# Four layers on sixteen graphs: wider sums of squares, and one projection block placed earlier

## The diff under test

The column of ones is dropped. The sum of squares is now the product with 128 columns of the tile `warm`, which is full of 0.5, into a whole bank, 128 equal columns per block; VectorE reads the first column of each block and divides by 0.5 x 512. On TensorE, `project0(1, 1)` now stands ahead of `transpose_rest(1)`.

```diff
+WARM = 0.5
...
-        ones = sb("ones", [P, 1])
...
                     pe.wait_ge(sqsum, a(s))
-                    if first and s == 0:
-                        pe.wait_ge(ones_sb, 1)
                     if s:
                         pe.wait_ge(ssq_sb, a(0))
                     for i in range(NB):
-                        last = mm(bank[4][:, 2 * i:2 * i + 1], sqT[s][:, 0, i * P:(i + 1) * P], ones[:, :],
+                        last = mm(bank[4][:, i * P:(i + 1) * P], sqT[s][:, 0, i * P:(i + 1) * P], warm[:, 0:P],
                                   start=True, stop=True)
...
                 if one:
                     project0(1, 0)
+                if one:
+                    project0(1, 1)
                 if two_:
                     transpose_rest(1)
-                if one:
-                    project0(1, 1)
...
-            V.memset(warm[:, :], 0.5).then_inc(warm_sb, 1)
-            V.memset(ones[:, :], 1.0).then_inc(ones_sb, 1)
+            V.memset(warm[:, :], WARM).then_inc(warm_sb, 1)
...
-                    V.tensor_scalar(ssq[s][:, :], bank[4][:, 0:2 * NB].rearrange("p (k o) -> p k o", o=2)[:, :, 0],
-                                    1.0 / HID, RMS_EPS, ALU.mult, ALU.add).then_inc(ssq_sb, 1)
+                    V.tensor_scalar(ssq[s][:, :], blocks(bank[4][:, :])[:, :, 0],
+                                    1.0 / (WARM * HID), RMS_EPS, ALU.mult, ALU.add).then_inc(ssq_sb, 1)
```

More of the change, by code:

```diff
@@ L267, in build @@
         warm_sb = sem("warm_sb")
-        ones_sb = sem("ones_sb")
         setup_dve = sem("setup_dve")
```

## The program it belongs to

```python
# x: (16, 512, 128), adj: (16, 512, 512); all shapes fp32
# layer 0
agg = eps * x + adj @ x
h = agg @ W1 + b1                                   # (512, 512) for one graph
h = h * rsqrt(mean(square(h), axis=-1) + 1e-6) * rms_weight
x = layernorm(x + silu(h) @ W2 + b2)
# layer 1
x = layernorm(x + d_norm(adj) @ (x @ Wl1) + bl1)
# layer 2: acts on nodes 0..24 of each graph (five groups of joints), two
# graph convolutions with hidden width 256, fused by softmax weights
x = layernorm(x + joints(x, adj))
# layer 3: xn = layernorm(x) * gamma + beta
x = layernorm(x + softplus(xn @ W_self + (I - A_norm) @ xn @ W_neigh))
```

## Baseline

| what | value |
|---|---|
| time, median of 3 runs | 501.54 us (500.67 to 503.69) |
| the profiled execution | 500.9 us, span 498.9 us |
| TensorE busy (PE) | 467.2 us, 94% |
| weight loads (PEld) | 377.0 us, 76% |
| VectorE busy | 360.6 us, 72% |
| ScalarE busy | 224.7 us, 45% |
| GpSimd busy | 290.4 us, 58% |
| mean granted TensorE clock, whole span | 0.966 |
| the same, 180 to 240 us, 240 to 300 us, 300 to 360 us, 360 to 420 us | 1.00, 0.94, 0.99, 0.95 |
| the same, 245 to 249 us and 361 to 365 us | 0.50, 0.50 |
| the same, 466 to 476 us | 0.50 |

### One profiled run, no edit

One profiled execution on the slowest core, in us unless ns is written; L12 is line 12 of the kernel. 1 busy time (PEld: TensorE's weight loads), 2 busy tenths in 40 slices (PEclk: granted clock), 3 DMA queues, 4 the chain that ended last, 5 costly groups with the idle time before them and its releaser, 6 DMA issues.

```text
span 498.9 us, 8519 instructions
## 1 busy us (share of the span) xinstructions
PE 467.2 (94%) x3016; PEld 377.0 (76%) x3016; DVE 360.6 (72%) x1198; ACT 224.7 (45%) x421; POOL 290.4 (58%) x402
## 2 busy tenths in 40 slices
PE   8987999999999999999999999999999999997891
PEld 5665768967798769967689668978689686894791
DVE  2678639787796778787586778977577867975566
ACT  3443475344832566334652557334744348503011
POOL 1263658466964488365755578554864558645522
PEclk9999999999999999999799999999889999999687
DMA  7660004100160004200150001500024001000002
GB/s 244 173 212 2 1 2 155 57 1 0 44 212 1 0 11 152 94 1 1 43 195 17 1 0 49 206 1 1 28 90 138 0 2 44 0 2 1 0 23 63
DMA packets 32752, 28.29 MB, mean 57 GB/s; under 512 B 4041, under 2 KB 24774, under 8 KB 32710
## 3 DMA queue, kind: packets, MB, share of 16 engines
q1 hardware_dynamic: 32710, 27.75, 17.2%
HBM read 23.55 MB, written 4.19 MB: 56 GB/s over the span
## 4 chain that ended last, share of the span: by engine, by line
PE 73%; DVE 11%; ACT 8%; issue 3%; DMA 2%; POOL 2%; SPq 0%; POOLq 0%; DVEq 0%; ACTq 0%
PE bank L641 11%; PE bank L499 10%; PE bank L517 8%; PE bank L584 6%; PE bank L550 6%; PE bank L492 5%; PE bank L757 4%; PE bank L776 4%; ACT hT L902 3%; ACT sqT L904 3%; PE bank L653 3%; PE bank L525 3%; PE bank L561 3%; PE bank L534 3%; DVE x L1129 3%
## 5 line engine op out<-in xcount | busy, mean ns | idle before, releaser
L584 PE MATMUL bank<-w,hT 128*128 128x128 f32 x512 | 66.1, 277 | 2.4 <-ACT hT L949 2.4
L550 PE MATMUL bank<-aggT,w 128*128 128x512 f32 x128 | 64.4, 628 | 0.0
L499 PE MATMUL bank<-adjT,x1s 128*128 128x512 f32 (+2 forms) x144 | 61.3, 547 | 3.1 <-DVE x1s L1313 3.1
L584 PEld LDWEIGHTS bank<-w,hT 128*128 128x128 f32 x512 | 60.8, 192 | 3.0 <-ACT hT L949 3.0
L641 PE MATMUL bank<-vs,adjT 128*128 128x128 f32 x512 | 61.3, 275 | 0.0
L641 PEld LDWEIGHTS bank<-vs,adjT 128*128 128x128 f32 x512 | 59.3, 192 | 0.0
L949 ACT ACTIVATE hT<-hT,rmsc 128x512 f32<-128x512 f32 x64 | 42.7, 713 | 34.5 <-DVE hT L1124 34.3
L877 ACT ACTIVATE adjT<-bank 128x512 f32<-128x512 f32 x64 | 38.0, 596 | 39.5 <-PE bank L492 39.5
L902 ACT ACTIVATE hT<-bank,b1c 128x512 f32<-128x512 f32 x56 | 39.9, 712 | 23.3 <-PE bank L550 23.3
L1561 POOL TENSOR_TENSOR x1b<-x,bl 128x512 f32<-128x512 f32 x16 | 27.9, 1743 | 36.8 <-DVE x L1308 36.8
L517 PE MATMUL bank<-adjT,xin 128*128 128x384 f32 (+2 forms) x192 | 48.1, 381 | 0.0
(11 more groups left out here) (147 smaller groups left out, 945.4 us busy)
## 6 DMA issues: line engine op xcount, KB each, us to landing
adjn_both<-adj SPq DMA_DIRECT2D x15, 1024.0 KB, 7.8
xin<-x SPq DMA_DIRECT2D x16, 256.0 KB, 7.8
out<-yout SPq DMA_DIRECT2D x16, 256.0 KB, 2.6
adjn_both<-adj SPq DMA_DIRECT2D x2, 512.0 KB, 5.2
gw<-L_gnn_W SPq DMA_DIRECT2D x1, 640.0 KB
gw<-L_gnn_W SPq DMA_DIRECT2D x5, 128.0 KB
w<-L_gnn_W SPq DMA_DIRECT2D x2, 256.0 KB, 5.5
con<-shape_constants SPq DMA_DIRECT2D x1, 268.5 KB, 9.1
```

Of the source, the lines that this page charges most:

```text
L499: last = mm(bank[3 + s][:, lo * P:hi * P], x1s[r][s][:, j, :], adjT[r][s][:, j, lo * P:hi * P], start=(j == 0), stop=(j == NB - 1))
L550: mm(hidden_bank(s, k)[:, :], w1[:, k * P:(k + 1) * P], aggT[s][:, :], start=True, stop=True).then_inc(hid_ps, 1)
L584: last = mm(b[:, i * P:(i + 1) * P], hT[s][:, k, i * P:(i + 1) * P], w2[:, k, :], start=(k == 0 and i == 0), stop=(k == HB - 1 and i == NB ...
```

## Forecast, written ahead of the run

TensorE, 94% busy, was taken to bound the stretch. From 501.5 us, 6.6 for the clock and 2 for the order came off and 0.5 for columns was added: 493.4, or 496.7 with one fall left; predicted 494.0, range 491.5 to 499.5.

## On the chip

Change in run time: -1.6%.

The kernel after takes 493.88 us (median of 4 runs, 493.67 to 494.98), against 502.62 us before (4 runs, 500.67 to 504.74). The ratio is 0.984, with a 95% interval of 0.980 to 0.988. The mean granted clock of TensorE differs from run to run (0.947 to 0.970 in 19 later runs of the kernel before), and the times with it; the ratios leave out runs over 1.5% above a kernel's fastest, the medians and ranges do not.

A forecast was written before the change was run, and what follows sets the result against it.

The forecast's parts named there:

- the clock: From graph convolution's first product to second projection, clock falls in two of seven pairs, 3.3 us each; both go, 6.6 us.
- Close to the edge: A graph convolution stretch whose clock falls in only two of seven pairs is near the limit, so both falls should go.
- The order: Moved projection block fills TensorE's 0.7 us wait per pair; the values' bank leaves about 0.3 us a pair, 2 us.
- The columns' own cost: Sums of squares, 128 records: at most 26 ns more each, mostly overlapped, 0 to 1 us; 0.5 us in the sum.
- The path to the other side: Falls don't depend on added columns, or shorter period brings two more, 6.6 us: 506.1 us; slower by over 1%: 0.04.

## Looking back

### Why the prediction was right, and which of its terms were off

The forecast was 494.0 us, and 493.88 us was measured. The kernel got faster because TensorE's clock no longer falls to half in two of the seven steady pairs: that is 6.6 of the 7.2 us between the two profiles. This main cause was foreseen. The gain of the new order was put too high, and that the total came out within 0.2 us is in part luck.

**Main cause: the clock. Right, and shown.** The prediction said that TensorE's clock falls to its 1.2 GHz level in two of the seven steady pairs, in the stretch of narrow products of the graph convolution, at 3.3 us each, and that real columns in the first sum of squares, which stands in that stretch, would stop both falls. After the change the granted clock is 1.00 in all seven pairs, and the same stretch takes 8.84 us where it took 12.14; 6.6 of the 7.2 us between the two profiles lie there. With the 128 columns alone, in the old order, the kernel took 494.5 us with no fall in a steady pair, and with the new order alone 505.2 us (median of ten runs) with four falls in the profile. With the columns in the first sum of a pair alone it took 494.3 us, with as many in the second sum, 8.6 us later, 500.3 us. So it is the columns that stream between the narrow products, at that place, that are worth the time. The Trainium skill (TensorE: Matmul & The Clock Gate, Part 1: The HAM clock gate) says that the default state is throttled and activity releases the throttle, and its table has two levels, 1.2 and 2.4 GHz. The window of 245 to 249 us before the change shows 0.50, the one at the same place after it 1.00, which agrees with the two levels; no run here shows the default state. TensorE was busy 4.00 of 4.00 us in the windows in which its clock fell, so the busy share didn't show the fall.

**Close to the edge: borne out as far as few runs can.** The prediction argued that a stretch that falls in two pairs of seven must be near the edge. With 8 columns in place of 128, two of four runs took 504 to 505 us at mean clocks of 0.95 and two took 491 and 496 us; with 64 columns all four stayed under 495 us. Before the change, 19 runs spread from 498.8 to 508.5 us, at mean clocks from 0.970 down to 0.947. Falls in steady pairs are counted only in the profiled runs, and a part of such a spread lies elsewhere: the first steady graph convolution began at 68.78 us in the profile with 64 columns and at 73.53 us in that with 128 in the first sum alone, and the ending took 81.22 us with the columns alone against 82.43 us after the change. The Trainium skill (TensorE: Matmul & The Clock Gate, Part 1: The HAM clock gate) says that the chip's activity window runs freely and doesn't reset when a kernel starts, which fits falls that come and go from run to run; no run here could set that phase.

**The order: direction right, size too large.** The prediction gave the earlier projection block 0.3 us a pair, 2 us in all: it fills the 0.7 us in which TensorE waited for graph 0's residual, and the products with W_neigh behind it (the values) then wait for their bank. Both happened: a wait of 4.8 us went and one of 3.1 us came. The pair got 0.18 us shorter, in both widths (56.59 to 56.42 us, 56.68 to 56.50 us), 1.3 us in seven pairs. The step that failed is taking the earlier start of the values as the gain. From the graph convolution's first product to the start of the values it was 201.77 - 183.60 = 18.17 us before and 201.27 - 183.27 = 18.00 after, though the wider sums cost 0.09 us of it; with the wide sums in the old order it was 203.21 - 184.95 = 18.26, so the order won 0.26 us there. But the values then took 202.68 - 201.27 = 1.41 us to the next products in place of 203.11 - 201.77 = 1.34: behind the new wait their first record took 347 ns, the others 275. Why the first one is longer isn't shown; its weight load began 0.03 us ahead of it, before the change 0.11 us.

**The columns' own cost: right in size.** 0.5 us was allowed. It is 0.09 us a pair, 0.6 us, and all of it comes from the second sum: with 128 columns in the first sum only the pair took 56.40 us, with them in the second only 56.49. A record of one column took 249 ns, one of 128 columns 283. The first sum with one column took 185.70 - 184.78 = 0.92 us to the next products, with its weight loads busy for all of it; with 128 it took 185.45 - 184.45 = 1.00 us, and the stretch around it was no longer for that (8.83 us both times).

**Where luck came in.** The sum started from 501.5 us, the median of three runs, while the profile that it was read from took 500.9 us. The sum came to 493.4 us, and 494 was taken, beside 496.7 should one fall stay; none did. These two excesses, 0.6 us each, more than made up for the 0.7 us too much for the order. A fourth run of the kernel before (504.74 us) then moved its median to 502.62, so the medians lie 8.7 us apart and the profiles 7.2. In 19 and 7 further runs its median was 501.70 and 500.99 us: the smaller difference is the better measure of the change.

**The path to the other side.** That the falls have nothing to do with the added columns, or only with the shift of the pairs, was the strongest counter-case, at 506 us. The columns alone removed them, so the first half is refuted. The order alone gave a median of 505.2 us and four falls in its profile, so a shorter pair can meet more falls than two; the ten runs (495.4 to 510.9 us) don't show that it does so on average.

### What to carry to other kernels

Where TensorE is busy throughout and still one stretch takes longer in some repetitions than in others, compare the same stretch of two repetitions by start times and look at the granted clock, not the busy share. A product with 128x128 weights and one moving column took almost no longer with 128 (0.09 us in a pair of 56.5), and at the right place the added columns can hold the clock: here 128 in place of one, worth 3.3 us per fall avoided, and in four runs 64 did as well. Place them in the narrow stretch itself, as the same columns 8.6 us later did not do it.

### What was not expected

- The order alone saved 0.18 us a pair at full clock and still gave a median of 505.2 us beside 501.7 us before, with falls in every second pair in its profile. Why they came there, and whether they do in most runs, wasn't settled: with 8 columns in the same order the pair has the same length (56.41 and 56.42 us), and the profiled run has no fall.
- One profile doesn't tell 8 columns from 128: the one with 8 has no fall in its steady pairs, and only the spread of four runs (491.0 to 505.3 us) speaks against it.
- The added columns don't keep the clock up everywhere. In the first step, with 128 columns in the first sum alone, it fell to half. From the transposes of the joints' adjacency (`ahatT`) there to the first steady graph convolution it took 73.53 - 30.85 = 42.68 us, against 70.26 - 30.32 = 39.94 us in the kernel after, which had no such fall. The same window of these two:

```profile
35.00:40.00 5.00, 5.00 (x25) 5.00 (x25) 0.69 (x3) 0.30 (x1) 2.24 (x2) 0.50 0.00 0
```

```profile
35.00:40.00 5.00, 4.18 (x34) 3.67 (x33) 3.65 (x14) 1.33 (x2) 2.12 (x4) 1.00 0.01 2
```

- Behind the last steady pair the profiles run the same products, yet the clock fell once more after than before. The windows of after and of before, 32.6 us behind the start of their last steady graph convolution:

```profile
441.90:452.70 10.80, 9.66 (x38) 6.39 (x38) 5.96 (x24) 3.58 (x6) 6.25 (x8) 0.84 0.01 2
```

```profile
449.20:460.00 10.80, 7.87 (x37) 5.41 (x38) 5.95 (x25) 3.58 (x6) 6.25 (x8) 1.00 0.01 2
```

  TensorE is busy 9.66 in place of 7.87 of 10.80 us, and the whole ending is only 0.1 us longer (82.43 against 82.32 us): at that place it has waits to spare, and a lower clock costs nothing. A fall is worth what the engine's slack there leaves of it.
